# Packing the short piece of a feed-forward into fewer matmuls and moving it to seventh place

### What is the reference?

```python
I = 1376
gate_up = jnp.einsum('bsh,oh->bso', x, w_gate_up)   # w_gate_up: (2 * 1376, 512)
d = gate_up.shape[-1] // 2
h = jax.nn.silu(gate_up[..., :d]) * gate_up[..., d:]
return jnp.einsum('bsi,hi->bsh', h, w_down)         # w_down: (512, 1376)
...
x = x + _L0_ffn_ref(_L0_cond_ref(x, cond_512, ...), L0_ffn_w_gate_up, L0_ffn_w_down)
x = x + _L1_ffn_ref(_L1_cond_ref(x, cond_512, ...), L1_ffn_up, L1_ffn_down, L1_ffn_perm)
```

### Which lines change?

The order of the pieces becomes six of 128 rows, the one of 96, four of 128. In the short piece the first bank takes the 96 gate rows and the last 32 of the up rows in one 128-column operand. The other 64 up rows stand in an operand of 128 columns too, 64 high parts beside their 64 low parts, multiplied by z_hi and by z_lo into the second bank; VectorE copies the lower half of that bank out, adds it to the upper half, and multiplies in two parts.

```diff
-FCH = [(c, min(P, FF - c)) for c in range(0, FF, P)]
-NF = len(FCH)
+NF = math.ceil(FF / P)
+SHORT, SHORT_ROWS = 6, FF % P
+REST = P // 2
+FCH = [(P * c, P) for c in range(SHORT)] + [(P * SHORT, SHORT_ROWS)]
+FCH += [(P * c + SHORT_ROWS, P) for c in range(SHORT, NF - 1)]
...
+            down_parts = raw[0:m, c % RAWS, n:n + LEN], down_part[0:m, c % DBUFS, :]
+            if c == SHORT:
+                rest = raw[:, c % RAWS, J * P:n].rearrange("p (j m) -> p j m", j=J)
+                at = 0 if up_part is u_hi else REST
+                pairs = u_hi[:, c % UBUFS, J * P:].rearrange("p (j m) -> p j m", j=J)[:, :, at:at + REST]
+                return (raw[:, c % RAWS, 0:J * P], up_part[:, c % UBUFS, 0:J * P]), (rest, pairs), down_parts
+            return (raw[:, c % RAWS, 0:n], up_part[:, c % UBUFS, 0:n]), down_parts
...
-                        dst = pair(c)[which][0:m, :]
+                        dst = pair(c)[which][0:P if c == SHORT else m, :]
+                        if c == SHORT and which == 1:
+                            for j in range(J):
+                                MM(dst, weight(u_hi, c, which, j), z_hi[:, j, :], start=(j == 0), stop=False)
+                                last = MM(dst, weight(u_hi, c, which, j), z_lo[:, j, :], start=False, stop=(j == J - 1))
+                            last.then_inc(ready, 1)
+                            continue
...
-                    V.tensor_tensor(hid[0:m, c % 2, :], hid[0:m, c % 2, :], pair(c)[1][0:m, :],
-                                    ALU.mult).then_inc(S.mul_done, 1)
+                    gate, up_rows = hid[:, c % 2, :], pair(c)[1]
+                    if c == SHORT:
+                        highs, from_lows = (r.rearrange("p (b n) -> p b n", b=GB) for r in (up_rows[0:REST, :], up_rows[REST:P, :]))
+                        lows = xin[0:REST, 0:GB, 0:NBLK]
+                        V.tensor_copy(lows, from_lows).then_inc(S.rest_added, 1)
+                        dve.wait_ge(S.rest_added, 1)
+                        V.tensor_tensor(highs, highs, lows, ALU.add).then_inc(S.rest_added, 1)
+                        V.tensor_tensor(gate[REST:m], gate[REST:m], pair(c)[0][m:P, :], ALU.mult)
+                        dve.wait_ge(S.rest_added, 2)
+                        m = REST
+                    V.tensor_tensor(gate[0:m], gate[0:m], up_rows[0:m, :], ALU.mult).then_inc(S.mul_done, 1)
```

More of the change, by code:

```diff
@@ L148, in __init__ @@
             self.mul_done = sem("mul_done")
+            self.rest_added = sem("rest_added")
             self.high_done = sem("high_done")
@@ L882, in weight @@
         def weight(t, c, which, j):
-            m = FCH[c][1]
+            m = P if c == SHORT else FCH[c][1]
             at = (which * J + j) * m
@@ L900, in piece_parts @@
             n = GATE_UP * m
-            return ((raw[:, c % RAWS, 0:n], up_part[:, c % UBUFS, 0:n]),
-                    (raw[0:m, c % RAWS, n:n + LEN], down_part[0:m, c % DBUFS, :]))
+            down_parts = raw[0:m, c % RAWS, n:n + LEN], down_part[0:m, c % DBUFS, :]
[5 more added lines that the diff above has]
+            return (raw[:, c % RAWS, 0:n], up_part[:, c % UBUFS, 0:n]), down_parts
         def piece_high(act, c):
@@ L1294, in hidden @@
                     dve.wait_ge(S.second_ready, c + 1)
-                    V.tensor_tensor(hid[0:m, c % 2, :], hid[0:m, c % 2, :], pair(c)[1][0:m, :],
-                                    ALU.mult).then_inc(S.mul_done, 1)
+                    gate, up_rows = hid[:, c % 2, :], pair(c)[1]
[9 more added lines that the diff above has]
+                    V.tensor_tensor(gate[0:m], gate[0:m], up_rows[0:m, :], ALU.mult).then_inc(S.mul_done, 1)
+                    m = FCH[c][1]
                     if c >= HBUFS:
@@ L1418, in shared_layouts @@
     gu = w_gate_up.T[pos]
-    a["gu"] = np.concatenate([gu[:, :, which * FF + i0:which * FF + i0 + m].reshape(P, J * m)
-                              for i0, m in FCH for which in range(2)], 1)
+    gate, up_rows = gu[:, :, 0:FF], gu[:, :, FF:2 * FF]
+    parts = []
+    for c, (i0, m) in enumerate(FCH):
+        first, second = gate[:, :, i0:i0 + m], up_rows[:, :, i0:i0 + m]
+        if c == SHORT:
+            first, second = np.concatenate([first, second[:, :, REST:]], 2), second[:, :, 0:REST]
+        parts += [first.reshape(P, -1), second.reshape(P, -1)]
+    a["gu"] = np.concatenate(parts, 1)
     natural = (np.arange(NBLK)[None] * J + np.arange(J)[:, None]).reshape(-1)
```

### What does the profiler show before the change?

One profiled execution on the slowest core, in us unless ns is written; L12 is line 12 of the kernel. 1 busy time (PEld: TensorE's weight loads), 2 busy tenths in 40 slices (PEclk: granted clock), 3 DMA queues, 4 the chain that ended last, 5 costly groups with the idle time before them and its releaser, 6 DMA issues.

```text
span 176.4 us, 2424 instructions; the slowest of 8 cores (174.7 to 176.4 us)
## 1 busy us (share of the span) xinstructions
PE 165.5 (94%) x912; PEld 132.5 (75%) x912; DVE 74.9 (42%) x192; ACT 51.5 (29%) x91; POOL 75.2 (43%) x84
## 2 busy tenths in 40 slices
PE   7949799999999999999999999999999999999990
PEld 7738468889888888888888888887788899965320
DVE  7895887245524412304040404324254374541350
ACT  6350492004314223418131313110400000617640
POOL 8388870009942584491725446960000000440044
PEclk9999969999999999999999999999999999999996
DMA  6699748803499996135040000000015337460014
GB/s 157 192 237 306 240 133 238 289 28 91 136 215 309 246 301 220 44 143 178 4 134 0 0 0 0 0 4 0 0 63 183 97 108 188 95 184 39 0 63 178
DMA packets 15243, 22.24 MB, mean 126 GB/s; under 512 B 1824, under 2 KB 10656, under 8 KB 14976
## 3 DMA queue, kind: packets, MB, share of 16 engines
q1 hardware_dynamic: 10912, 12.98, 26.1%
q10 hardware_dynamic: 3680, 7.01, 13.2%
q0 software_dynamic: 640, 2.10, 3.7%
HBM read 15.01 MB, written 3.15 MB: 103 GB/s over the span
## 4 chain that ended last, share of the span: by engine, by line
PE 81%; ACT 5%; DVE 5%; DMA 3%; issue 2%; POOLq 1%; POOL 1%; SPq 0%; ACTq 0%
PE bank L922 17%; PE bank L924 16%; PE bank L923 16%; PE bank L849 11%; PE bank L655 4%; ACT hid L1239 3%; DMA const<-in_const 3%; PE bank L1161 3%; PE bank L559 2%; PE bank L1146 2%; PE bank L560 2%; DVE h L614 1%; ACT z_hi L870 1%; PE bank L1172 1%; POOLq L932 1%
## 5 line engine op out<-in xcount | busy, mean ns | idle before, releaser
L918 POOL TENSOR_TENSOR u_lo<-raw,u_hi 128x1024 fp32r<-128x1024 f32 (+1 forms) x11 | 26.6, 2416 | 44.7 <-ACT d_hi L912 30.4
L924 PE MATMUL bank<-z_hi,u_lo 128*128 128x512 f32 (+1 forms) x84 | 32.7, 390 | 0.0
L922 PE MATMUL bank<-z_hi,u_hi 128*128 128x512 f32 (+1 forms) x84 | 32.7, 389 | 0.0
L923 PE MATMUL bank<-z_lo,u_hi 128*128 128x512 f32 (+1 forms) x84 | 32.7, 389 | 0.0
L1295 DVE TENSOR_TENSOR hid<-hid,bank 128x512 f32<-128x512 f32 (+1 forms) x11 | 7.6, 688 | 57.2 <-PE bank L924 57.2
L849 PE MATMUL bank<-taps,xin 128*126 128x128 f32 (+1 forms) x192 | 23.4, 275 | 0.0
L849 PEld LDWEIGHTS bank<-taps,xin 128*126 128x126 f32 (+1 forms) x192 | 22.4, 190 | 0.7 <-issue 0.4
L1006 POOL DMA_INDIRECT picked<-x_columns,pcol_i x4 | 4.0, 1008 | 35.6 <-DMA x_columns<-columns 34.7
L923 PEld LDWEIGHTS bank<-z_lo,u_hi 128*128 128x128 f32 (+1 forms) x84 | 15.6, 185 | 3.6
L924 PEld LDWEIGHTS bank<-z_hi,u_lo 128*128 128x128 f32 (+1 forms) x84 | 15.6, 185 | 3.5
L922 PEld LDWEIGHTS bank<-z_hi,u_hi 128*128 128x128 f32 (+1 forms) x84 | 15.6, 185 | 3.4
(11 more groups left out here) (156 smaller groups left out, 233.3 us busy)
## 6 DMA issues: line engine op xcount, KB each, us to landing
raw<-in_gu ACTq DMA_DIRECT2D x7, 512.0 KB, 4.8
raw<-in_dn ACTq DMA_DIRECT2D x7, 256.0 KB, 6.2
raw<-in_gu SPq DMA_DIRECT2D x3, 512.0 KB, 7.9
taps<-taps SPq DMA_DIRECT2D x8, 192.0 KB, 3.4
taps<-taps SPq DMA_DIRECT2D x4, 288.0 KB, 3.3
xin<-in_xc SPq DMA_DIRECT2D x1, 1024.0 KB, 8.3
res<-in_xr SPq DMA_DIRECT2D x1, 1024.0 KB, 7.1
x_rows<-res SPq DMA_DIRECT2D x4, 256.0 KB, 2.3
```

The lines of the kernel that those rows point to most:

```text
L918: last = G.tensor_tensor(low, src, high.bitcast(F32), ALU.subtract)
L922: MM(dst, a_hi, b_hi, start=first, stop=False)
L923: MM(dst, a_hi, b_lo, start=False, stop=False)
L924: return MM(dst, a_lo, b_hi, start=False, stop=final)
```

### What were the times without the change?

| | |
|---|---|
| time, median of 3 runs | 178.07 us (177.33 to 179.06) |
| time of the profiled execution | 178.32 us |
| its span, slowest core (all cores) | 176.4 us (174.7 to 176.4) |
| TensorE busy, share of the span | 165.5 us, 94% |
| VectorE, ScalarE, GpSimd busy | 42%, 29%, 43% |
| mean granted TensorE clock of the cores | 0.979 to 0.995 of full speed |
| share of the chain that ended last | TensorE 81%, ScalarE 5%, VectorE 5%, DMA 3% |

### What happened to the run time?

Run time went down by 0.52%.

| | before | after |
|---|---|---|
| time, median of 20 runs each | 178.11 us | 177.31 us |
| ratio after to before | | 0.9948, 95% interval 0.9931 to 0.9965 |
| span of the profiled execution, all cores | 174.7 to 176.4 us | 173.5 to 174.8 us |
| instructions on TensorE | 912 matmuls | 908 matmuls |
| VectorE busy | 74.9 us | 78.3 us |

The kernel is faster by 0.52%, which is 0.93 us of 178.11. The interval lies wholly on the faster side; its ends are 0.6 and 1.2 us. Here and in the experiments the medians take in every run, while a ratio leaves out runs in which one die was slower at a lower granted clock (three of the 20 after the change), so a ratio isn't the quotient of the medians.

The account below looks back on a forecast made before the run. The prediction took TensorE alone to bound the feed-forward stage. Four matmuls fewer at 0.23 us save 0.9 us, with VectorE's extra work hidden: 178.07 - 0.9 = 177.1 us, range 176.1 to 178.2 us.

Parts of the forecast that it names:

- TensorE alone bounds the stage: Feed-forward stage: TensorE is busy all of the time at full granted clock, each matmul taking 0.23 us of the chain.
- A matmul costs the same whether its weights have 96 columns or 128: Feed-forward chain of waits: each matmul takes 0.23 us at either width.
- The term for the matmuls that go: Short piece's gate and up products: 24 matmuls become 20, four go at 0.23 us, 0.9 us less on the chain.
- VectorE's extra work is hidden where the piece now stands: Short piece in seventh place: a copy, an addition and one more product, about 1.8 us, hidden behind TensorE's matmuls.
- the second bank wanted again after over 7 us: Short piece's second bank: wanted only two pieces later, after 12 down and 20 or more gate and up matmuls.
- The last piece, now whole, still splits in time: End of feed-forward: VectorE's 1.9 us of splitting fit under the 12 down matmuls (2.8 us) ahead of the first needing it.
- The later stages keep their length: Stages behind the feed-forward: they begin 0.9 us earlier and should keep their length.
- The strongest way to the other side: Edge stage and row transfers behind the feed-forward give back 0.9 us and 0.3 us more through transfer collisions: 178.4 us.

### Why was the prediction right?

The main cause of the measured 0.9948 (178.11 to 177.31 us) is the four matmuls that the packing takes out of a stage in which TensorE never waits. With the short piece moved, unpacked, and four of its up matmuls left out, with none of the packing's VectorE work, the kernel's ratio to the kernel before was 0.9943; with sixteen left out it was 0.9795. Against the kernel with the move alone the stage lost 0.91 and 3.71 us, 0.23 us for each matmul. The stage is the time from VectorE's first product in the feed-forward to its last residual addition.

- **TensorE alone bounds the stage, at 0.23 us a matmul and not at the 389 ns that the profile gives as the mean duration of one.** Right. The stage got 1.04 us shorter on every core, from 84.91 to 83.87 us, and TensorE stayed busy in it at full granted clock.
- **A matmul costs the same whether its weights have 96 columns or 128.** The forecast said both take 0.23 us, and this missed by a little. Two pieces with 30 matmuls between their results lay 6.80 us apart when all were full and 6.93 us when 24 had 96 columns: 0.2267 against 0.2322 us. The term for the matmuls that go was forecast as 0.9 us and measured as 24 x 0.2322 - 20 x 0.2267 = 1.04 us. The whole kernel's 0.93 us has an interval from 0.6 to 1.2 us, so that it falls on the forecast's 0.9 and not on 1.04 is luck.
- **VectorE's extra work is hidden where the piece now stands.** Right, and needed, but the work was priced too low. From the bank to the split result VectorE took 6.0 us, not the 3.7 us that the forecast's terms give (1.8 extra and 1.9): the copy took 0.69 us and not 0.42, and beside GpSimd's subtractions the cast took 1.45 us and not 0.43, the subtraction 1.67 and not 0.69. It still idled 2.15 us before the next piece. The forecast had the second bank wanted again after over 7 us; in the kernel's order 42 matmuls stand between (12 down, 24 gate and up, 6 down), 42 x 0.2267 = 9.5 us, and VectorE had read the bank after 2.8 us (98.67 - 95.83). With the packing kept and the short piece last, where 12 down matmuls stand between the piece's up matmuls and the first that needs its result, TensorE idled 1.53 us and the kernel took 180.65 us, ratio 1.0111.
- **The move itself brings nothing.** The forecast gave it no term, and with the move alone the kernel took 178.69 us, ratio 1.0015 (0.9991 to 1.0039), and the stage kept its 84.91 us.
- **The last piece, now whole, still splits in time.** Right: the first residual addition follows the piece's product by 3.40 us, which is 15 matmuls at 0.2267 us without a wait, against 3.42 us before.
- **The later stages keep their length.** Right: 37.5 us from the last residual addition to the end of the span on core 0, before and after. The strongest way to the other side, that the transfers behind the feed-forward give the time back, didn't happen, nor did it when the sixteen left-out matmuls shortened the stage by 3.7 us (171.1 - 133.57 = 37.5 us on core 0).

### What carries over to other kernels?

Where one engine is busy without a gap, count its instructions and take the step from start to start, not the duration of one; a narrower operand saved nothing here (0.2322 us with 96 columns against 0.2267 with 128), only a matmul that vanished did. Packing high and low parts into unused columns moves a sum to another engine, so ask in which place of the pipeline that engine's added latency has the most matmuls between itself and its first reader: the same packing was worth -0.5% in seventh place and +1.1% at the end. And price an idle gap on TensorE at more than its length: here 1.5 us of it was followed by 1.6 us lost at the lower clock on two cores of eight.

### What did the runs show of the hardware?

**Narrower weights are not faster.** A matmul with a moving operand of 512 columns took 0.0055 us longer from start to start with 96 weight columns than with 128, although its weight load is shorter in the trace of the kernel before (161 against 188 ns). The page "TensorE: Matmul & The Clock Gate" of the Trainium skill says in its section "LDWEIGHTS (loading the stationary operand)" that the load's time goes by the columns; the trace agrees on that direction, but the step goes the other way, so the shorter load isn't passed on to it here. Why 96 columns take longer stays open.

**A clock fall after a short gap.** In the kernel with the packing at the end, 1.53 us of idle time in an otherwise full stage was followed by matmuls of 0.43 us for 3.5 us on core 4, with a granted clock of 0.63 in the window from 132 to 136 us. Core 1 had such a stretch too, with a granted clock of 0.50 from 130 to 132 us. Cores with the same gap differ: core 0 kept 1.00. In the other five kernels, which have no such gap, the first to last residual additions lie 9.24 to 9.29 us apart on all cores. Why two cores of eight fell stays open.

**VectorE and GpSimd in each other's way.** GpSimd on core 3 after the change, beside VectorE's split of the short piece into high and low parts:

```profile
97.47 2.40 POOL L930 TENSOR_TENSOR u_lo<-raw,u_hi 128x1024 fp32r<-128x1024 f32 x1 [3.51 <-ACT d_hi L924]
99.83 1.48 POOL L930 TENSOR_TENSOR d_lo<-raw,d_hi 128x512 fp32r<-128x512 f32 x1
```

VectorE's cast began at 98.70 us and ended at 100.15 us, 1.45 us in place of 0.43, about 0.3 us after GpSimd's first subtraction ended; GpSimd's second took 1.48 us in place of 1.29; and VectorE's subtraction, begun at 100.18, ended at 101.85, 0.5 us after that, 1.67 us in place of 0.69. The two products of 32 and 64 rows (97.28 and 97.99 us), which take one operand from a bank, kept their 0.69 us beside GpSimd. With the packing at the end, where no GpSimd instruction runs beside them, the same cast and subtraction took 0.42 and 0.69 us. The page "SBUF — State Buffer" of the Trainium skill, section "SBUF: two separate sides", says that the two engines share one pair of ports as an exclusive lock, which goes for a whole instruction to whoever starts first, and that VectorE needs it in a mode that uses both ports or with two inputs in SBUF. These rows agree in which instructions were held up and in the order: the one that came second ended shortly after the other. The ends aren't exact, 0.28 and 0.54 us after GpSimd's, less than VectorE's two instructions take alone.
